# Moving loads, zero fills and one sequence's output product ahead in a three-stage float32 kernel

### What does this kernel compute?

```python
x = x + conv(group_norm(x))                  # conv: x is taken to 34*18 spectral points; each has its own
                                             # orthogonal 64x64 matrix, from a linear solve; then the inverse DFT
t = to_tokens(x)                             # 16 sequences of 1024 tokens with 64 channels
t = t + attn(layer_norm(t))
t = t + moe(layer_norm(t))                   # 8 experts, the top 2 of each token, hidden size 682

def attn(x):
    q, k, v = split(x @ qkv_w + qkv_b)                       # 4 heads of 16
    a = softmax(causal(q @ k.T / 4)) @ v
    par = layer_norm(x + a @ o_w + o_b)                      # the output product and its normalisation
    Q, K = elu(par @ rq_w + rq_b) + 1, elu(par @ rk_w + rk_b) + 1
    V = par @ rv_w + rv_b
    rec = (Q . cumsum(K outer V)) / (Q . cumsum(K) + 1e-6)   # the linear recurrence, in tiles of 128 tokens
    seq = layer_norm(par + rec @ ro_w + ro_b)
    g = sigmoid(concat(par, seq) @ cg_w + cg_b)
    merged = g * par + (1 - g) * seq
    return layer_norm(merged + gelu(merged @ f1 + b1) @ f2 + b2)
```

### What does the change do?

- `orthogonal_filter`: its matrix buffer is now two separate halves that live on after it. For the last group two of four `H` chunks are made a slot earlier. Once group 3 has been stored, the inverse transform's first two tables and groups 0 to 3 of `filtered` are loaded into the free half.
- `inverse_dft`: loads only the last group at its start; the loops are unrolled; the constants of `attention` are loaded, five of its buffers are filled, and the tokens of sequences 0 and 1 are kept in SBUF.
- `attention`: starts without those loads and fills; five smaller fills and one copy are GpSimd's.
- Sequence 0's output product and first normalisation are steps 26 to 34 of the softmax pipeline. Up to the recurrence, sequence 0 goes ahead of sequence 1 on every engine.
- `turned_times` contracts over the 64 rows that are not zero, in place of 128. The recurrence's intra products are two of 64 rows and 256 columns in place of one of 128 rows and 512 columns, handled for two tiles at a time.

```diff
@@ chunk_events
+    if s == SLOT_LAST - 1:
+        yield "make", 0, ("H", last, 0)
+        yield "make", 2, ("H", last, 1)
+        return
...
@@ orthogonal_filter, sync
+                        if (g, c) == (NGRP - 2, CL - 1):
+                            for n in range(2):
+                                sp.wait_ge(z_sent[n], 64 * (zn + 1))
+                            sp.dma_start(late["tab"][:, 0], idft[0]).then_inc(early_in, 16)
+                            for k in range(NGRP - 1):
+                                sp.dma_start(late["zf"][:, k], filtered[k].rearrange("f (c n) -> f c n", c=2)
+                                             ).then_inc(early_in, 16)
+                            sp.dma_start(late["tab"][:, 1], idft[1]).then_inc(early_in, 16)
@@ inverse_dft
-            sp.dma_start(zf[:], filtered.rearrange("g f (c n) -> f g c n", c=2)).then_inc(once_in, 16)
+            sp.dma_start(zf[:, NGRP - 1], filtered[NGRP - 1].rearrange("f (c n) -> f c n", c=2)).then_inc(zf_in, 16)
...
+                if i == 3:
+                    sp.dma_start(ahead["W"], packed).then_inc(weights_in, 16)
+                    sp.dma_start(ahead["PB"], biases).then_inc(weights_in, 16)
+                    sp.dma_start(ahead["F2"], f2).then_inc(weights_in, 16)
+                if i == 4:
+                    sp.dma_start(ahead["R"], rows.partition_broadcast(P)).then_inc(weights_in, 16)
+                    sp.dma_start(ahead["K"], masks).then_inc(weights_in, 16)
...
+            for name in ("BD", "v", "rv", "negm"):
+                dve.memset(ahead[name], 0.0).then_inc(blank, 1)
+            dve.memset(ahead["mx"], -HUGE).then_inc(blank, 1)
...
+                act.activation(ahead["t"][:, :, i, :], tok[:, j, 0:2 * C].rearrange("p (q c) -> p q c", q=2),
+                               ACT.Copy).then_inc(kept, 1)
@@ attention
+AHEAD_AT = {26: 0, 27: 1, 28: 2, 29: 3}
+AHEAD_VARIANCE, AHEAD_POWER, AHEAD_NORM = 31, 33, 34
@@ attention, gpsimd
             power(0)
+            for a in (q2BD, x, kept, taken_e, live):
+                pool.memset(a[:], 0.0).then_inc(G["ones_set"], 1)
...
+                    if u == AHEAD_POWER:
+                        power(5 * b + 3, (0,))
                     if u == 34:
                         send(b, 0, slice(0, PT // 2))
+                power(5 * b + 3, (1,))
                 send(b, 0, slice(PT // 2, PT))
-                power(5 * b + 3)
@@ attention, tensor
-                pe.matmul(bank(q, n), W[:, w.start + cols.start:w.start + cols.stop],
-                          xT[:, q].rearrange("p a t -> p (a t)"), start=True, stop=True).then_inc(SQ[q][sem], 1)
+                half = slice(C * r, C * r + C)
+                pe.matmul(bank(q, n), W[half, w.start + cols.start:w.start + cols.stop],
+                          xT[half, q].rearrange("p a t -> p (a t)"), start=True, stop=True).then_inc(SQ[q][sem], 1)
...
+            def ahead(b, n):
+                side_free(b, "ahead", n, None)
+                if n == 0:
+                    wait_apart(pe, G["o_ready"], 2 * PT * b + PT, G["apart"])
+                if n >= 2:
+                    wait_apart(pe, SQ[0]["oT_ready"], 2 * b + n - 1, G["apart"])
+                for k in range(2):
+                    a = 2 * (n % 2) + k
+                    dst = ps[:, TAIL_BANK, k * P:(k + 1) * P]
+                    if n < 2:
+                        last = pe.transpose(dst, o[:, 0, 2 * a:2 * a + 2, :].rearrange("p i c -> p (i c)"), ident)
+                    else:
+                        last = pe.matmul(dst, oT[:, 0, a, :], W[:, PACK["o"]], start=True, stop=True)
+                last.then_inc(SQ[0]["ot_ps" if n < 2 else "ao_ps"], 1)
...
+                    if u == 2 * NC + LAG - 1:
+                        wait_apart(pe, SQ[0]["pr_ready"], b + 1, G["apart"])
+                        turn_one(b, 0, pr, 0, "prt_ps")
...
+                pe.wait_ge(SQ[0]["prT_ready"], b + 1)
+                turned_times(0, prT, "rq", 0, 2, "rec_ps")
+                turned_times(0, prT, "rq", 1, 3, "rec_ps")
...
+                turn_one(b, 1, o, 0, "ot_ps")
+                turned_times(0, prT, "rk", 0, 1, "rec_ps")
+                turned_times(0, prT, "rk", 1, 0, "rec_ps")
+                pe.wait_ge(SQ[1]["oT_ready"], b + 1)
+                times(1, oT, "o", 1, "ao_ps")
...
+                turn_keys(0)
+                wait_apart(pe, SQ[1]["pr_ready"], b + 1, G["apart"])
+                turn_one(b, 1, pr, 0, "prt_ps")
+                sums(0)
...
+                        for c in (2 * m, 2 * m + 1):
+                            for r in range(2):
+                                half = slice(2 * HP * r, 2 * HP * (r + 1))
+                                last = pe.matmul(bank(q, r)[:, c % 2 * 2 * P:(c % 2 + 1) * 2 * P], tile_of(q, 1, c)[half],
+                                                 BD[half, q, c, 2 * r:2 * r + 2, :].rearrange("p h t -> p (h t)"),
+                                                 start=True, stop=True)
@@ attention, vector, in the softmax pipeline's steps
+                    if u == AHEAD_VARIANCE:
+                        dve.wait_ge(G["ao_read"], 2 * b + 2)
+                        variance(0, x)
+                    if u == AHEAD_NORM:
+                        normed(0, pr, 5 * b + 3, "ln1").then_inc(SQ[0]["pr_ready"], 1)
@@ attention, vector, behind it
+                elu_out(0, 0)
+                elu_out(0, 1)
+                residual(1, "ao_ps", 1)
+                variance(1, x)
+                elu_out(0, 2)
+                elu_out(0, 3)
+                normed(1, pr, 5 * b + 3, "ln1").then_inc(SQ[1]["pr_ready"], 1)
+                values_out(rv, 2, "rv_ps", "rv_ready", "rv", both[:1])
+                spread(0, "elu_done", 4 * b + 4, "q_spread", both[:1])
+                for n in range(4):
+                    elu_out(1, n)
```

More of the change, by code:

```diff
@@ L283, in chunk_events @@
 def chunk_events(s):
+    last = NGRP - 1
+    if s == SLOT_LAST - 1:
+        yield "make", 0, ("H", last, 0)
+        yield "make", 2, ("H", last, 1)
+        return
+    if s == SLOT_LAST:
+        yield "make", 1, ("H", last, 2)
+        yield "use", 0, ("H", last, 0)
+        yield "make", 0, ("H", last, 3)
+        for c in range(1, CL):
+            yield "use", (0, 2, 1, 0)[c], ("H", last, c)
+        return
     chunks = chunk_order(s)
@@ L897, in _ @@
+            sp.wait_ge(weights_in, 16 * 5)
         @block.tensor
         def _(pe):
[L899 to L909, removed]
+            pe.wait_ge(early_in, 16 * (NGRP + 1))
@@ new lines, in _ @@
+            for i in range(PT):
+                j = i % 2
+                if i >= 2:
+                    pe.wait_ge(tab_in[j], 16 * (i // 2))
+                    pe.wait_ge(added, 2 * i - 2)
+                for half in range(2):
+                    for n in range(NGRP * 2):
+                        if i == 0 and half == 0 and n == 2 * NGRP - 2:
+                            pe.wait_ge(zf_in, 16)
+                        last = pe.matmul(ps[:, 2 * j + half, :], tab[:, j, n, :],
+                                         zf[:, n // 2, n % 2, half * BANK:(half + 1) * BANK],
+                                         start=n == 0, stop=n == NGRP * 2 - 1)
+                    last.then_inc(conv, 1)
@@ L1141, in _ @@
         def _(sp):
-            for dst, src in ((W[:], packed), (PB[:], biases), (F2[:], f2), (R[:], rows.partition_broadcast(P)),
-                             (K[:], masks)):
-                sp.dma_start(dst, src).then_inc(G["consts_in"], 16)
             of_sequence = tokens.rearrange("n b c -> b n c")
@@ L1174, in _, with power @@
         def _(pool):
-            pool.wait_ge(G["ones_set"], 11)
-            pool.wait_ge(G["consts_in"], 16 * 5)
-            def power(n):
-                for q, S in both:
+            def power(n, which=(0, 1)):
+                for q in which:
+                    S = SQ[q]
                     pool.wait_ge(S["lnv"], n + 1)
@@ L1463, in _ @@
+                turned_times(1, prT, "rk", 0, 1, "rec_ps")
+                turned_times(1, prT, "rk", 1, 0, "rec_ps")
+                pe.wait_ge(SQ[1]["relu_done"], 4 * b + 2)
+                times(1, prT, "rv", 2, "rv_ps")
+                turn_keys(1)
+                sums(1)
+                for m in range(PAIRS + 1):
                     for q, S in both:
-                        if c == 0:
+                        if m == PAIRS:
+                            continue
+                        if m == 0:
@@ L1488, in _ @@
-                        last.then_inc(S["ro_ps"], 1)
+                        for d in (2 * m - 2, 2 * m - 1):
+                            if d >= 2:
+                                pe.wait_ge(S["r_ready"], PT * b + d - 1)
+                            dst = out_heads(bank(q, 2 + d % 2))
+                            for h_ in range(HEADS):
+                                at = d * VW + h_ * (DH + 1)
```

(7 more changed lines are left out.)

400 lines of the change are left out of this document (213 added, 187 removed).

### What did one profiled run look like?

One profiled execution on the slowest core, in us unless ns is written; L12 is line 12 of the kernel. 1 busy time (PEld: TensorE's weight loads), 2 busy tenths in 40 slices (PEclk: granted clock), 3 DMA queues, 4 the chain that ended last, 5 costly groups with the idle time before them and its releaser, 6 DMA issues. The chain is left out here.

```text
span 5177.3 us, 105483 instructions
## 1 busy us (share of the span) xinstructions
PE 3840.4 (74%) x39792; PEld 2379.8 (46%) x39792; DVE 3073.8 (59%) x7767; ACT 1629.3 (31%) x2710; POOL 1138.4 (22%) x1736
## 2 busy tenths in 40 slices
PE   7883777878675397777777878787777861999991
PEld 5873665768565243443435353444435341333330
DVE  2268769585984017665665757666656663555554
ACT  2232323232223003233232323233242321555550
POOL 2000001000100012324132232414141332434341
PEclk8886676767666698888888979888888975999995
DMA  3110010101000220000000000000000001222224
GB/s 149 48 13 2 7 15 3 18 4 19 2 5 9 63 96 16 13 5 13 2 12 5 6 12 5 13 5 13 5 12 2 9 11 41 86 86 82 83 80 135
DMA packets 223650, 156.17 MB, mean 30 GB/s; under 512 B 168688, under 2 KB 190079, under 8 KB 222248
## 3 DMA queue, kind: packets, MB, share of 16 engines
q1 hardware_dynamic: 199020, 114.14, 8.4%
q0 software_dynamic: 20736, 27.45, 1.7%
q10 hardware_dynamic: 3456, 8.39, 0.4%
HBM read 102.74 MB, written 47.70 MB: 29 GB/s over the span
## 5 line engine op out<-in xcount | busy, mean ns | idle before, releaser
L2250 DVE TENSOR_TENSOR moe_hid<-moe_act,moe_ps 114x512 f32<-114x512 f32 x432 | 296.9, 687 | 335.5 <-ACT moe_act L2166 324.3
L1575 ACT ACTIVATE attn_probs<-attn_ps 128x1024 f32<-128x1024 f32 x320 | 299.9, 939 | 502.4 <-PE attn_ps L1306 500.2
L1306 PE MATMUL attn_ps<-attn_q2BD,attn_qk 64*128 64x512 f32 (+1 forms) x1280 | 343.4, 612 | 128.8 <-DVE attn_mx L1821 82.6
L660 POOL MEMSET orth_A<- 32x48 f32 (+1 forms) x800 | 104.5, 131 | 1442.0 <-PE orth_ps L511 1408.9
L2106 PE MATMUL moe_ps<-moe_xT,moe_W 64*114 64x512 f32 x1728 | 413.9, 610 | 1.4 <-ACT moe_xT L2155 1.4
L1293 PE MATMUL attn_ps<-attn_BD,attn_qk 64*128 64x512 f32 (+1 forms) x1280 | 357.8, 649 | 29.5 <-DVE attn_BD L1809 18.5
L2268 POOL DMA_INDIRECT returned<-moe_y,moe_reply x288 | 276.2, 959 | 456.2 <-DVE moe_y L2239 359.2
L1220 POOL TENSOR_TENSOR attn_probs<-attn_probs,attn_K 128x512 f32<-128x512 f32 x128 | 170.7, 1347 | 897.6 <-ACT attn_probs L1575 897.4
L1206 POOL DMA_INDIRECT sent<-attn_parcel,attn_place_i x288 | 287.3, 998 | 135.9 <-issue 83.7
L2166 ACT ACTIVATE moe_act<-moe_ps 114x512 f32<-114x512 f32 x432 | 258.1, 597 | 143.3 <-PE moe_ps L2106 135.1
L1181 POOL TENSOR_TENSOR attn_rstd<-attn_st,attn_minus_half 128x8 f32<-128x8 f32 x86 | 149.1, 1734 | 577.0 <-DVE attn_st L1667 576.2
(11 more groups left out here) (290 smaller groups left out, 7731.6 us busy)
## 6 DMA issues: line engine op xcount, KB each, us to landing
moe_W<-w SPq DMA_DIRECT2D x72, 342.0 KB
moe_W<-w SPq DMA_DIRECT2D x72, 171.0 KB
moe_x<-sent SPq DMA_DIRECT2D x72, 130.0 KB
sum_got<-returned SPq DMA_DIRECT2D x16, 512.0 KB, 3.3
dft_tab<-dft SPq DMA_DIRECT2D x1, 4640.0 KB, 21.0
spectrum<-dft_spec SPq DMA_DIRECT2D x5, 928.0 KB, 3.6
orth_E<-spectrum SPq DMA_DIRECT2D x20, 232.0 KB
idft_zf<-filtered SPq DMA_DIRECT2D x1, 4640.0 KB
```

The source lines that it names most:

```text
L1306: last = pe.matmul(pair_banks("score", n)[:, r, late * 2 * P:4 * P], tile_of(q, 1, j)[half], q2BD[half, (TILES2 * q + t) % 2, late:2, :, : ...
L1575: act.activation(probs[:, u % RP, :, late:2].rearrange("p b i h t -> p b (i h t)"), pair_banks("score", u)[:, :, late * 2 * P:4 * P], ACT.Exp,
L2250: dve.tensor_tensor(hid[:, j % 2, c, :], act1[:, c % 3, :], ps[0:EHC, 2 * (c % 3) + 1, :], ALU.mult).then_inc(S["hid_done"], 1)
```

### What were the times without the change?

| | us |
|---|---|
| median of 3 runs | 5197.46 (5194.74 to 5202.04) |
| profiled execution, its own time | 5179.07 |
| its span | 5177.3 |
| TensorE busy in the span | 3840.4 (74%) |
| VectorE busy in the span | 3073.8 (59%) |
| 1717.00 to 1790.00: TensorE busy, DMA rate | 0.00, 92 GB/s |
| 1790.00 to 1860.00: TensorE busy, granted clock | 69.78, 0.96 |
| 2000.00 to 2126.00, softmax pipeline of the first pass: TensorE, VectorE, GpSimd busy | 105.89, 83.30, 38.13 |
| 2126.00 to 2165.00, up to the recurrence's sums: TensorE, VectorE, ScalarE busy | 21.08, 22.91, 17.94 |
| 2165.00 to 2220.00, recurrence and normalisation: TensorE, VectorE busy | 43.21, 40.21 |
| first `o` transpose (L1434) of the first pass and last of the eighth | 2126.1, 4137.4 |

### What happened to the run time?

The edit saved 4.3% of the run time.

| | before | after |
|---|---|---|
| median, us | 5199.75 | 4980.93 (4954.83 to 4988.77, 4 runs) |
| ratio, with 95% interval | | 0.9573 [0.9529, 0.9618] |
| span of the profiled execution, us | 5177.3 | 4980.2 |
| TensorE busy, us | 3840.4 | 3770.9 |
| VectorE busy, us | 3073.8 | 3064.3 |

The kernel is faster by 219 us by the medians and by 197 us by the two profiled spans. The profiled execution of the kernel before took 5179.07 us, 16 us less than the fastest of its timed ones, so some 20 of the 219 us stand in neither trace. One of the four timed executions of the kernel before took 7388.65 us, far from all others; it counts in the median of the four, but not in the ratio. Without it the median is 5197.46 us and the gain 217 us.

A forecast was written before the change was run, and what follows sets the result against it. The prediction took engines waiting in a chain, not a full engine, as the bound. Gains of 65 + 8 + 13 + 96 (12 us a pass in eight) = 182 us gave 5197.5 - 182 = 5015 us, 8 times in 10 between 4960 and 5085.

The forecast's parts named there:

- Idle time before the inverse DFT: Start of the inverse DFT: products begin at about 1717, losing some 8 us to the last group and clock; 65 us gained.
- Half the last group's chunks a slot earlier: End of the filter: half of the last group's chunks are made earlier, while TensorE waits anyway; 8 us gained.
- Start of attention: Between attention's first fill and first statistic: 16.3 us of fills and loads go, GpSimd's fills hold ScalarE back; 13 us gained.
- The way to the recurrence: Each attention pass, first output transpose to recurrence: 45.7 us of latency become 32 with sequence 0 ahead, 14 less.
- Delay in the softmax pipeline: Each attention pass: VectorE's normalisation puts off the places and so GpSimd's sends and last masks; 3 to 4 us lost.
- Products over half the rows: Each attention pass: products over half the rows give 2 us.
- The recurrence stays bound by VectorE: Recurrence of each attention pass: VectorE remains the engine that bounds it; no gain was counted there.

### Why was the prediction right in its sum and wrong in its terms?

The time was forecast at 5015 us (4960 to 5085) and came out at 4980.93 us: the range held, the gain was 219 us and not 182. Outside attention the forecast had 65 + 8 + 13 = 86 us and the traces have 82 us. Inside attention the order was put too high, the half rows too low, and the recurrence at nothing; these errors largely cancelled. That the sum came so near, 12 us a pass forecast and 14.7 measured, is in good part luck.

**The main cause of the gain.** It has two halves. Some 82 us come from the start of the inverse DFT and of attention, where engines sat idle for loads and fills: 66.3 us less from the filter's last write to the inverse DFT's last addition, and 15.7 us less from there to attention's first statistic. Of the 66.3 us the loads' earliness gives 45.7 and their being made one by one 20.6. Some 117 us come from the eight passes of attention (2434.4 to 2317.1 us), and most of that from TensorE work in stretches that TensorE fills, not from the new order. With the products over half the rows put back to full rows alone, attention took 52 us more and the kernel 58; with the recurrence put back to one product of 128 rows at a time alone, attention took 38 us more and the kernel 40; with the new order undone alone, attention took 17 us more and the kernel 25. The times of the kernel are differences of medians; by the ratios to the kernel before, measured beside each, they are 63, 41 and 38 us, each by 25 to 30 us either way. The three sum to 106 of the 117 us in the traces; the rest is not attributed.

**Idle time before the inverse DFT: 65 us expected, 66.3 measured.** The size is right, and so is the reasoning that only one group would still be waited for (4.07 us) and that the products would lose some 8 us by it and by a lower clock: from the first product to the last addition it is 147.7 us, against 140.7 before. But the whole of it was put down to loads made earlier. With the loads put back to the start of the inverse DFT alone the stretch took 197.5 us, against 151.9 with them early and 218.1 before, and the kernel took 35 us more. So earliness gives 45.7 us. The other 20.6 us were not reasoned: made as separate loads they let TensorE start 53.1 us after the first of them and not 73.0.

**Half the last group's chunks a slot earlier: 8 us expected, 15.7 measured in the tail.** From the last update of the solve to the filter's last write it was 42.5 us and is 26.8 us. But nothing of it is left at the filter's end in the two profiled runs, because the solve's last update came 15.2 us later. Of that 12 us had gathered before the early loads and the moved chunks. The other 3 us were overlooked in the forecast: the early loads stand in the queue in front of the load that the moved chunks need, TensorE waited 16.8 us for it, and ScalarE had the chunks' copies done only when the solve was due for its next step there; with the loads made late alone it had them done 13.4 us ahead of that step. In seven traces with the new filter the last update is 7 to 19 us later than in the one trace of before, and the filter ends 2 us earlier in the mean. TensorE's granted clock does not tell them apart: from 600 to 800 us it was 0.71 before and 0.68 to 0.73 in the seven. Whether the change makes the first part of the solve later stays open, and so whether these 8 us were gained.

**Start of attention: 13 us expected, 15.7 measured.** Near in size. The fills and loads in front of attention's first statistic are gone; no run undid this part alone.

**The way to the recurrence: 14 us a pass expected, 6.5 measured.** This is the term that was mis-sized most. It was reasoned that with sequence 0 finished up to its normalisation in the softmax pipeline, 45.7 us would become 32. Counted from the pipeline's last transpose, the stretch fell from 48.3 to 37.9 us in the mean, but with both sequences side by side again and all else as in the changed kernel it is 44.4 us: only 6.5 us are the order's. What gave the other 3.9 us was not tried. The step that failed is the credit for sequence 0's lead: sequence 1's own chain remains. It goes through output product, normalisation, features, transposed keys and sums, 38.8 us from the pipeline's last transpose to the first mask in the first pass, and having sequence 0 ahead only takes its work out of that chain's way. With the sequences one after the other but sequence 0 not ahead, the stretch is 46.5 us, longer than side by side.

**Delay in the softmax pipeline: 3 to 4 us a pass expected, 4.4 measured, by another mechanism.** It was said that the normalisation on VectorE would put off the places, and with them GpSimd's sends and last masks. In front of the places VectorE waits for TensorE in every pass, 3.81 us in the first. What is late is the last transposes of the maxima, which TensorE makes before it makes what the places need: 126.0 us after the first product of the maxima, against 122.4 us with the order undone, 3.6 of the 4.4 us. TensorE takes the fourth piece of the output product first, behind a wait of 1.81 us for VectorE, and its residual keeps the transposes waiting 0.85 us more. The mechanism of the forecast did appear once the fourth piece was moved one step later: then TensorE waited 3.08 us for the places, and nothing was gained (5002.14 us, pipeline 152.1 us against 151.2).

**Products over half the rows: 2 us a pass expected, 6 to 7 measured.** Mis-sized by a factor of three. The forecast gave no reason for its 2 us. With half rows two products on different halves start within 0.01 us of each other and take the time of one: the first layer of the feed-forward part went from 72.1 to 44.4 us of busy time in eight passes, and the q and k products at the start from 65.6 to 41.4 us. Both stand where TensorE is nearly full, so nearly all of it showed.

**"The recurrence stays bound by VectorE": wrong.** In the kernel before, TensorE was busy 30.80 of 32.30 us there, VectorE 25.27. The rows behind the forecast had a stretch of 55 us that held the recurrence and a normalisation, in which the two engines look alike (43.21 and 40.21). With less TensorE work the recurrence takes 28.3 us at a full granted clock, 4 us less, where no gain was expected; with only the recurrence put back it takes 32.7 us. Whether the half rows or the pairs of tiles gave this was not tried.

Per pass, then, the forecast had 14 + 2 + 0 - 4 = 12 us. By the traces it is 6.5 for the order, 6.5 for the rows, 4.7 with the recurrence put back (37.6 us in eight passes, 3.0 of each 4.7 in the recurrence itself) and -4.4 in the pipeline, 13.3, of 14.7 in all.

### What carries over to other kernels?

Before saying which engine binds a stretch, cut the window to that stretch alone: 55 us with two phases in it showed both engines at three quarters, where 32.3 us of the recurrence alone showed TensorE at 95%. A contraction with rows of zeros is worth halving where TensorE is full, since two products on different halves of the rows overlap, and worth nothing where a chain between engines sets the time. Work put into the free places of an in-order pipeline is not free: judge it by what stands directly behind it on both engines, and count what is left of the second item's own chain before crediting a latency gain. And a load moved ahead in a queue stands in front of another one: look who waits for that.

### What did the runs show that was not expected?

The same recurrence takes 28.3 us or up to 32.4 us, and what differs with it is the granted clock. Second pass of the changed kernel, against 28.30 us at a granted clock of 0.99 in its fifth pass (TensorE busy 25.53 us, VectorE 24.85 us); the columns are start and end, length, busy us of TensorE, its weight loads, VectorE, ScalarE and GpSimd, then the granted clock:

```profile
2354.10:2386.50 32.40, 29.43 (x212) 27.07 (x212) 25.13 (x79) 0.60 (x1) 11.74 (x11) 0.85 0.04 11
```

The instructions are the same, VectorE's busy time too (25.13 against 24.85 us), TensorE's is 29.43 against 25.53. Of the eight passes of the changed kernel four took 28.3 us and four 30.1 to 32.4. What TensorE did just before does not settle it: ahead of the 32.40 us TensorE was granted 0.60 on the way to the recurrence, but in the kernel with sequence 0 not ahead a way at 0.58 was followed by 28.30 us at 0.99. In the changed kernel the eight recurrences took 11.5 us more than eight of 28.3 us; had all eight been like the second, it would be some 30 us (an estimate from these rows), more than the 17 us that the order is worth in attention. With the order undone six of the eight ran at 0.99, so part of what the order gained was lost here. The Trainium skill, "TensorE: Matmul & The Clock Gate", section "Part 1: The HAM clock gate", has two levels for this clock, 1.2 and 2.4 GHz; the traces agree in that a stretch in which TensorE did nothing (before, 1717 to 1790) shows 0.50 and a full one (the recurrence before) 1.00; the clock record of both traces has no third value, so values between are means over a stretch.
